# One normalising product per chunk and an eighth weight merge per attention chunk, in a layer of attention and merged experts on eight cores

## The chip, the cores and the metric

The kernel runs on the 8 cores of one Trainium2 chip. Each core computes 2048 tokens of one of four batches (two cores share a batch) and all cores run the same program, with nothing sent between them. The metric is device time in microseconds (us) of the slowest core. Engines are named as the profile names them: PE (TensorE), DVE (VectorE), ACT (ScalarE), POOL (GpSimd), SP (SyncE).

## The reference, cut to what matters

```
xn  = layernorm(x)                                  # x: 4 x 4096 x 1024
q, k = rms(xn @ wq) * q_norm_w, rms(xn @ wk) * k_norm_w     # rms over all 1024 columns
v    = xn @ wv                                      # 8 heads of 128
att  = softmax(q k^T / sqrt(128) + alibi, window of 16 back) v @ wo
g    = mean over tokens of gate(xn)                 # 8 numbers per batch
mW1  = W1 + sum_e g[e] * TW1[e];  mW2 = W2 + sum_e g[e] * TW2[e]
ffn  = gelu(xn @ mW1^T + mb1) @ mW2^T + mb2         # 1024 -> 4096 -> 1024
out  = x + att + ffn
```

Nine matrices W1, TW1[0..7] and nine W2, TW2[0..7] are read once by each core, in float32.

## The kernel before

**Stages.** First x is normalised and the gate g is computed (to about 152 us in the profiled execution). Then the attention stage runs ten chunks of 208 tokens (the last has 176), i = 0 to 9, software pipelined over eleven passes of one loop: pass i projects Q, K and V of chunk i and finishes the softmax of chunk i-1, in two halves j = 0 and 1. Then F1 (L412: the first ffn matrix and the gelu) and F2 (L427: the second one, with the output projection wo).

**The weight stream.** The 18 weight matrices come from HBM as transfers of 1 MB (1.0486 million bytes, 128 x 2048 float32), issued by SP into a ring of four slots (L199 to L209). A slot is filled again when the merge that read it is done. **Merge m** (L463) is one DVE instruction on 128 x 2048 elements: with g = m // 8 and e = m % 8 it adds g[e] * TW[e] to group g. A merge with e = 0 reads two transfers, so eight merges read nine. The seventh in a group writes to acc, the eighth (e = 7) writes the merged weights in bf16 to a slot of m1 (groups 0 to 15, for F1) or m2 (groups 16 to 31, for F2). Merges 0 to 263 are executed in order. F1 group g needs merge 8g+7. Merges whose slot in m1 is used again wait for the F1 group that read it (semaphore t_f1, L472).

**The attention stage on each engine.** Every engine executes its own list in the order in which the code is written. DVE (L584): in pass i it executes seven merges (PER_IT) and between them, for chunk i-1, `rowmax` (L554, two reductions from PSUM) and `normalise` (L563, reciprocal and a product) of both halves, and for chunk i `norm` of Q and of K (L574), eight instructions each, one for a head. ACT: `exps` (L735), `raws` (L713: for a pair of heads a copy of the projection to float32, and its squares to bf16), `rms` (L723: Ln and Exp give 1/rms as a 128 x tokens tile rbq or rbk), `putp`, `putv`, `puty`. PE: `scores` (L308, waits for norm Q and norm K of its chunk), `proj`, `sumsq` (L328), `ptrans`, `vproj`, `pv`. POOL writes each chunk's result y to HBM (yd, 416 KB). All projections share four PSUM banks that ACT empties.

Of the kernel before, what the change touches and what calls it, by code (L numbers as in the profile page):

```python
# [28 lines left out]
SLOTS = 9  # L29
PER_IT = 7  # L30
# [22 lines left out]
def build_program():  # L53
# [80 lines left out]
    sqq = take(NQ).rearrange("p (h t) -> p h t", t=QW)  # L134
    sqk = take(NK).rearrange("p (h t) -> p h t", t=QW + WIN)
# [8 lines left out]
    assert o <= 106 * KB  # L144
    m1 = [zb(106 + 4 * s, 2048) for s in range(SLOTS)]
    m1v = [m.rearrange("p (k f) -> p k f", f=256) for m in m1]
    u = zb(0, 65536).rearrange("p (f t) -> p f t", t=OWN)
# [761 lines left out]
```

## Time and profile before

Median 1192.67 us of 3 runs (1192.61 to 1194.68). The profiled execution took 1192.7 us; its slowest core (5) has a span of 1190.8 us from the first to the last instruction, the others 1174.8 to 1189.1 us.

| view, core 5 | what it shows |
|---|---|
| PE | 919.6 us busy, 77% of the span |
| DVE | 800.5 us, 67% |
| ACT | 373.9 us, 31% |
| DMA | 358.43 MB, 301 GB/s over the span; SP's queue (weights and x) 324.03 MB |
| merges (L485) | 198 + 33 + 33 instructions, 452.4 + 75.4 + 75.3 us |
| norm Q and K (L580) | 160 instructions, 57.8 us |

An engine's share over the whole span says little here, since the stages have different limits: a change in the attention stage has to be read from the windows of that stage, and from what the weight stream does behind it. "DMA share" is the mean busy share of the core's 16 DMA engines.

### The profile page before, as it was taken

To read this page: it belongs to the slowest core of one execution; us is meant where nothing else is said; L and a number is where in the kernel's file an instruction comes from. 1 tells how busy PE (TensorE), PEld (TensorE's weight loads), DVE (VectorE), ACT (ScalarE), POOL (GpSimd) and SP (SyncE) were. 2 spreads that over 40 slices of the span, in tenths; PEclk is the share of its full clock that TensorE was granted. 3 is DMA by queue.
4 is the path that set the end of the run, shared out by engine and by line. 5 is a ranking of instruction groups with operands and counts; after the bars stand their busy time and mean duration, and the time that the engine had idled before them with its cause. 6 is when DMAs were issued, how large, how long until landed. Compare 5 with 4: busy or idle time off the path is not lost.

```text
span 1190.8 us, 15251 instructions; the slowest of 8 cores (1174.8 to 1190.8 us)
## 1 busy us (share of the span) xinstructions
PE 919.6 (77%) x5362; PEld 508.5 (43%) x5362; DVE 800.5 (67%) x689; ACT 373.9 (31%) x955; POOL 15.3 (1%) x26
## 2 busy tenths in 40 slices
PE   4899997888888867999999956756737383757567
PEld 2455486676776743444444422322213131323222
DVE  4836088999988998666666636656565566656574
ACT  5666546666666663434433300000000000000000
POOL 0000000000000000000000000000000000000000
PEclk9999999999999997999999978887858697878878
DMA  9898369989998999999999999999999999999995
GB/s 300 265 203 222 102 202 313 301 262 310 302 297 297 301 310 322 329 333 339 332 343 329 334 331 329 333 324 314 326 331 319 336 316 334 327 316 337 312 291 214
DMA packets 54938, 358.43 MB, mean 301 GB/s; under 512 B 6512, under 2 KB 6672, under 8 KB 16592
## 3 DMA queue, kind: packets, MB, share of 16 engines
q1 hardware_dynamic: 46512, 324.03, 82.0%
q0 software_dynamic: 2992, 16.78, 6.4%
q10 hardware_dynamic: 5360, 16.65, 4.2%
q8 instruction: 44, 0.72, 0.3%
q14 instruction: 30, 0.25, 0.1%
HBM read 353.25 MB, written 12.58 MB: 307 GB/s over the span
## 4 chain that ended last, share of the span: by engine, by line
DMA 54%; DVE 23%; PE 12%; issue 7%; ACT 3%; SPq 1%; DVEq 0%; ACTq 0%
DMA ring_s<-ws 50%; DVE acc_s L485 14%; PE bank L282 8%; DVE Z_s L580 4%; DVE Z_s L485 2%; ACT Z_s L741 2%; DMA ring_s<-x 2%; DMA ring_s<-wl 2%; PE bank L304 2%; PE bank L257 1%; PE bank L458 1%; DVE nmax_s L559 1%; SPq L195 0%; DVE lnst_s L499 0%; DVE Z_s L625 0%
## 5 line engine op out<-in xcount | busy, mean ns | idle before, releaser
L485 DVE SCALAR_TENSOR_TENSOR acc_s<-ring_s,gbc_s,acc_s 128x2048 f32<-128x2048 f32 (+1 forms) x198 | 452.4, 2285 | 165.4 <-DMA ring_s<-ws 155.0
L438 PE MATMUL bank<-Z_s 128*128 128x512 bf16 x992 | 248.1, 417 | 172.6 <-DVE Z_s L485 171.6
L438 PEld LDWEIGHTS bank<-Z_s 128*128 128x128 bf16 x992 | 103.4, 105 | 317.1 <-issue 221.7
L422 PE MATMUL bank<-xnT_s,Z_s 128*128 128x512 bf16 x1024 | 222.9, 381 | 0.0
L422 PEld LDWEIGHTS bank<-xnT_s,Z_s 128*128 128x128 bf16 x1024 | 100.6, 98 | 121.9 <-issue 2.2
L485 DVE SCALAR_TENSOR_TENSOR acc_s<-ring_s,gbc_s 128x2048 f32<-128x2048 f32 (+1 forms) x33 | 75.4, 2286 | 98.4 <-DMA ring_s<-ws 95.0
L304 PE MATMUL bank<-xnT_s,Z_s 128*128 128x208 bf16 (+3 forms) x1280 | 126.7, 261 | 1.2 <-ACT Z_s L720 1.1
L803 ACT ACTIVATE Z_s<-bank,cf_s 128x512 bf16<-128x512 f32 x128 | 87.0, 689 | 122.7 <-PE bank L422 122.7
L304 PEld LDWEIGHTS bank<-xnT_s,Z_s 128*128 128x128 bf16 x1280 | 120.2, 101 | 3.2 <-issue 1.9
L485 DVE SCALAR_TENSOR_TENSOR Z_s<-ring_s,gbc_s,acc_s 128x2048 bf16<-128x2048 f32 (+1 forms) x33 | 75.3, 2283 | 13.6 <-DMA ring_s<-ws 10.4
L741 ACT ACTIVATE Z_s<-bank,nmax_s 104x120 bf16<-104x120 f32 (+1 forms) x160 | 55.0, 369 | 78.4 <-DVE nmax_s L559 78.4
L354 PE MATMUL bank<-Z_s,xnT_s 128*120 128x512 bf16 (+1 forms) x320 | 74.0, 380 | 1.0 <-ACT Z_s L720 1.0
L450 PE MATMUL bank<-xnT_s,Z_s 128*128 128x512 bf16 x256 | 58.8, 390 | 13.6 <-DMA Z_s<-wo 13.6
L580 DVE SCALAR_TENSOR_TENSOR Z_s<-Z_s,cf_s 128x208 bf16<-128x208 f32 (+3 forms) x160 | 57.8, 433 | 16.0 <-ACT Z_s L733 16.0
L282 PE MATMUL bank<-xnT_s,Z_s 128*128 128x512 bf16 x256 | 61.9, 396 | 4.6 <-ACT xnT_s L661 4.6
L499 DVE BATCH_NORM_STATS2 lnst_s<-ring_s 128x6 f32<-128x512 f32 x64 | 40.2, 670 | 28.5 <-DMA ring_s<-x 28.5
L282 PE MATMUL bank<-Z_s 128*128 128x512 bf16 x256 | 57.7, 379 | 0.0
L694 ACT ACTIVATE Z_s<-bank,cf_s 128x512 bf16<-128x512 f32 x64 | 43.9, 686 | 39.9 <-PE bank L282 39.5
L354 PEld LDWEIGHTS bank<-Z_s,xnT_s 128*120 128x120 bf16 (+1 forms) x320 | 40.6, 132 | 23.1 <-issue 1.2
L719 ACT ACTIVATE Z_s<-bank 128x416 f32<-128x416 f32 (+3 forms) x80 | 45.0, 562 | 5.4 <-PE bank L304 5.4
L720 ACT ACTIVATE Z_s<-bank 128x416 bf16<-128x416 f32 (+3 forms) x80 | 45.6, 571 | 0.0
L450 PEld LDWEIGHTS bank<-xnT_s,Z_s 128*128 128x128 bf16 x256 | 25.5, 100 | 45.8 <-issue 17.1
(66 smaller groups left out, 530.8 us busy)
## 6 DMA issues: line engine op xcount, KB each, us to landing
ring_s<-ws SPq DMA_DIRECT2D x279, 1024.0 KB, 10.2
ring_s<-x SPq DMA_DIRECT2D x15, 1024.0 KB, 13.4
ring_s<-wl SPq DMA_DIRECT2D x18, 512.0 KB, 6.1
Z_s<-gw SPq DMA_DIRECT2D x8, 512.0 KB, 15.3
xnT_s<-yd POOLq DMA_DIRECT2D x1, 4096.0 KB, 23.0
yd<-Z_s POOLq DMA_DIRECT2D x9, 416.0 KB, 7.1
cb_s<-xoT ACTq DMA_DIRECT2D x7, 512.0 KB, 15.4
Z_s<-xoT ACTq DMA_DIRECT2D x7, 512.0 KB, 10.8
```

Of the source, the lines that this page charges most:

```text
L282: mm = tensor.matmul(bank[n % 4], gw1[:, ot, kt, :], rhs, start=(kt == 0), stop=(kt == 7))
L304: mm = tensor.matmul(ps[:, hh * N:(hh + 1) * N], w[:, kt, h * 128:(h + 1) * 128], xnT3[:, kt, c0:c0 + N], start=(kt == 0), stop=(kt == 7))
L354: mm = tensor.matmul(ps[0:bk, :], xnT3[:, kt, c0:c0 + bk], wv[:, kt, hf * 512:(hf + 1) * 512], start=(kt == 0), stop=(kt == 7))
L422: mm = tensor.matmul(bank[(n + 4) % 8], m1v[g % SLOTS][:, kt, ft * 128:(ft + 1) * 128], xnT3[:, kt, WIN + tb * 512:WIN + (tb + 1) * 512], ...
L438: mm = tensor.matmul(ps, m2v[k % 2][:, ft, :], u[:, 16 * half + ft, tb * 512:(tb + 1) * 512], start=(half == 0 and ft == 0), stop=(half == ...
L450: mm = tensor.matmul(bank[4 * (c % 2) + tb], wo[:, kt, :], yT3[:, kt, tb * 512:(tb + 1) * 512], start=False, stop=False)
L485: vector.scalar_tensor_tensor(dst, slot(k)[:, w], gbc[:, e:e + 1], slot(k - 1)[:, w] if e == 0 else acc[:, w], op0=ALU.mult, op1=ALU.add). ...
L580: ins = vector.scalar_tensor_tensor(dst[:, h, 0:N], raw[:, h, 0:N], w[:, h:h + 1], rb[:, 0:N], op0=ALU.mult, op1=ALU.mult)
L719: scalar.activation(raw[:, 2 * pr:2 * pr + 2, 0:N], ps, AF.Copy)
L720: scalar.activation(sq[:, 2 * pr:2 * pr + 2, 0:N], ps, AF.Square, scale=1.0 / 32.0).then_inc(a_un, 1)
L741: ins = scalar.activation(pB[j][0:bq, h, 0:bk], sB[h // 4][0:bq, h % 4, 0:bk], AF.Exp, bias=nmax[0:bq, 8 * j + h:8 * j + h + 1], accum_out ...
L803: scalar.activation(u[:, ft, tb * 512:(tb + 1) * 512], bank[(n + 4) % 8], AF.Gelu_apprx_tanh, bias=mb1[:, ft:ft + 1]).then_inc(a_gl, 1)
```

## The change

Five edits, all in or around the attention stage.

1. `norm`: the eight per-head instructions (raw x weight x 1/rms) become one `tensor_tensor` of 128 x 8 x N float32 elements (N = 208 for Q, 224 for K) by rbq or rbk, read eight times over, to bf16. The norm weights move: qwc * kwc is formed once (qkw, a new small DVE instruction behind the load of the constants), and ACT multiplies K's copy by it, now one instruction per head (128 x 224, scale from a per-partition column) in place of one per pair.
2. The squares of Q and K share six rotating buffers of two heads, and V has three rotating buffers in place of two times two.
3. The space goes to a tenth slot of m1 (`SLOTS`), with a table PLACE for where the slots lie; m2 uses the slots 8 and 9.
4. `PER_IT` = 8: every pass executes eight merges, the last one seven, so 87 merges are in the attention stage's list, where 77 were.
5. The order of DVE's list in a pass is written anew.

```
-SLOTS = 9
-PER_IT = 7
+SLOTS = 10
+PER_IT = 8
+PLACE = (2, 3, 4, 5, 6, 7, 0, 1, 8, 9)
...
-    sqq = take(NQ).rearrange("p (h t) -> p h t", t=QW)
-    sqk = take(NK).rearrange("p (h t) -> p h t", t=QW + WIN)
+    sqs = [take(2 * (QW + WIN)).rearrange("p (h t) -> p h t", t=QW + WIN) for _ in range(6)]
...
-    vB = [[take(1024) for _ in range(2)] for _ in range(2)]
+    vB = [take(1024) for _ in range(3)]
...
-    m2 = [m1[8], m1[7]]
+    m2 = [m1[8], m1[9]]
...
             if e == 7 and 16 <= g < 18:
-                vector.wait_ge(t_f1, 8 * (24 - g) + 8)
+                vector.wait_ge(t_f1, 8 * (g - 8) + 8)
...
+        vector.tensor_tensor(qkw, qwc, kwc, op=ALU.mult).then_inc(v_w, 1)
...
-            for h in range(8):
-                ins = vector.scalar_tensor_tensor(dst[:, h, 0:N], raw[:, h, 0:N], w[:, h:h + 1],
-                                                  rb[:, 0:N], op0=ALU.mult, op1=ALU.mult)
-            ins.then_inc(done, 1)
+            vector.tensor_tensor(dst[:, :, 0:N], raw[:, :, 0:N],
+                                 rb[:, 0:N].unsqueeze(1).to_broadcast([128, 8, N]),
+                                 op=ALU.mult).then_inc(done, 1)
...
             merge(m)
-            if i:
-                normalise(i - 1, 0)
-            merge(m + 1)
-            if i:
-                rowmax(i - 1, 1)
-            merge(m + 2)
-            if i < NCH:
-                norm(i, 0)
-            if i:
-                normalise(i - 1, 1)
+            merge(m + 1)
+            merge(m + 2)
+            if i:
+                rowmax(i - 1, 1)
+                normalise(i - 1, 0)
             merge(m + 3)
             merge(m + 4)
             if i < NCH:
+                norm(i, 0)
+            if i:
+                normalise(i - 1, 1)
+            merge(m + 5)
+            if i < NCH:
                 norm(i, 1)
-            merge(m + 5)
             merge(m + 6)
+            if i < NCH:
+                merge(m + 7)
...
-        for m in range(PER_IT * (NCH + 1), 264):
+        for m in range(PER_IT * (NCH + 1) - 1, 264):
...
+            if which:
+                for hh in range(2):
+                    h = 2 * pr + hh
+                    scalar.activation(raw[:, h, 0:N], ps[:, hh, :], AF.Copy, scale=qkw[:, h:h + 1])
+            else:
+                scalar.activation(raw[:, 2 * pr:2 * pr + 2, 0:N], ps, AF.Copy)
+            scalar.activation(sq[:, :, 0:N], ps, AF.Square,
+                              scale=1.0 / 32.0).then_inc(a_un, 1)
```

**DVE, one pass of the attention stage.** A row is one instruction (or several alike) with its line, what it writes and reads, and the semaphores it waits for: d_ring is a transfer of the weight stream, t_s the scores from PE, a_ex the exponentials and a_rb the 1/rms from ACT. Before, from the first rowmax of pass 2:

```order
L559 TENSOR_REDUCE nmax_s<-bank 104x4 [waits t_s] x2
L485 SCALAR_TENSOR_TENSOR acc_s<-ring_s,gbc_s,acc_s 128x2048 [waits d_ring0,v_mg]
L568 RECIPROCAL zsum_s<-zsum_s 104x8 [waits a_ex]
L570 TENSOR_TENSOR Z_s<-Z_s,zsum_s 104x960 [waits v_rz]
L485 SCALAR_TENSOR_TENSOR Z_s<-ring_s,gbc_s,acc_s 128x2048 [waits d_ring1,v_mg]
L559 TENSOR_REDUCE nmax_s<-bank 104x4 [waits t_s] x2
L485 SCALAR_TENSOR_TENSOR acc_s<-ring_s,gbc_s 128x2048 [waits d_ring2,d_ring3,v_mg]
L580 SCALAR_TENSOR_TENSOR Z_s<-Z_s,cf_s 128x208 [waits a_rb]
L580 SCALAR_TENSOR_TENSOR Z_s<-Z_s,cf_s 128x208 x7
L568 RECIPROCAL zsum_s<-zsum_s 104x8 [waits a_ex]
L570 TENSOR_TENSOR Z_s<-Z_s,zsum_s 104x960 [waits v_rz]
L485 SCALAR_TENSOR_TENSOR acc_s<-ring_s,gbc_s,acc_s 128x2048 [waits d_ring0,v_mg]
```

and the changed kernel, from the same place:

```order
L562 TENSOR_REDUCE nmax_s<-bank 104x4 [waits t_s] x2
L487 SCALAR_TENSOR_TENSOR acc_s<-ring_s,gbc_s 128x2048 [waits d_ring2,d_ring3,v_mg]
L487 SCALAR_TENSOR_TENSOR acc_s<-ring_s,gbc_s,acc_s 128x2048 [waits d_ring0,v_mg]
L487 SCALAR_TENSOR_TENSOR acc_s<-ring_s,gbc_s,acc_s 128x2048 [waits d_ring1,v_mg]
L562 TENSOR_REDUCE nmax_s<-bank 104x4 [waits t_s] x2
L571 RECIPROCAL zsum_s<-zsum_s 104x8 [waits a_ex]
L573 TENSOR_TENSOR Z_s<-Z_s,zsum_s 104x960 [waits v_rz]
L487 SCALAR_TENSOR_TENSOR acc_s<-ring_s,gbc_s,acc_s 128x2048 [waits d_ring2,v_mg]
L487 SCALAR_TENSOR_TENSOR acc_s<-ring_s,gbc_s,acc_s 128x2048 [waits d_ring3,v_mg]
L582 TENSOR_TENSOR Z_s<-Z_s 128x1664 [waits a_rb]
L571 RECIPROCAL zsum_s<-zsum_s 104x8 [waits a_ex]
L573 TENSOR_TENSOR Z_s<-Z_s,zsum_s 104x960 [waits v_rz]
```

Between the first rowmax and the second stood two merges and a normalise, now three merges; norm Q stood directly behind one merge after the second rowmax, now two merges and a normalise stand between; and norm Q is one row of 128 x 1664.

**DVE, the end of the attention stage's list.** The last two of the sixteen small instructions that merge the biases, and the merges after them. Before:

```order
L609 SCALAR_TENSOR_TENSOR cf_s<-cf_s,gbc_s 128x32 [waits v_mb]
L613 SCALAR_TENSOR_TENSOR cf_s<-cf_s,gbc_s 128x8 [waits v_mb]
L485 SCALAR_TENSOR_TENSOR acc_s<-ring_s,gbc_s,acc_s 128x2048 [waits d_ring3,v_mg]
L485 SCALAR_TENSOR_TENSOR acc_s<-ring_s,gbc_s,acc_s 128x2048 [waits d_ring0,v_mg]
L485 SCALAR_TENSOR_TENSOR Z_s<-ring_s,gbc_s,acc_s 128x2048 [waits d_ring1,v_mg,t_f1]
```

and in the changed kernel:

```order
L612 SCALAR_TENSOR_TENSOR cf_s<-cf_s,gbc_s 128x32 [waits v_mb]
L616 SCALAR_TENSOR_TENSOR cf_s<-cf_s,gbc_s 128x8 [waits v_mb]
L487 SCALAR_TENSOR_TENSOR Z_s<-ring_s,gbc_s,acc_s 128x2048 [waits d_ring2,v_mg,t_f1]
L487 SCALAR_TENSOR_TENSOR acc_s<-ring_s,gbc_s 128x2048 [waits d_ring3,d_ring0,v_mg]
L487 SCALAR_TENSOR_TENSOR acc_s<-ring_s,gbc_s,acc_s 128x2048 [waits d_ring1,v_mg]
```

The first merge that waits for F1 (t_f1, the end of F1 group 0) was merge 79, the third behind the biases; it is now merge 87, the first behind them.

**ACT, K's copies of one chunk.** Before, the first pair of heads, the rms of Q, and the second pair:

```order
L719 ACTIVATE Z_s<-bank 128x448 [waits t_un,v_k]
L720 ACTIVATE Z_s<-bank 128x448
L728 ACTIVATE Z_s<-bank 128x208 [waits t_ss]
L733 ACTIVATE Z_s<-Z_s 128x208 [waits a_rl]
L719 ACTIVATE Z_s<-bank 128x448 [waits t_un]
```

and in the changed kernel:

```order
L728 ACTIVATE Z_s<-bank,cf_s 128x224 [waits t_un,v_k]
L728 ACTIVATE Z_s<-bank,cf_s 128x224
L731 ACTIVATE Z_s<-bank 128x448
L739 ACTIVATE Z_s<-bank 128x208 [waits t_ss]
L744 ACTIVATE Z_s<-Z_s 128x208 [waits a_rl]
L728 ACTIVATE Z_s<-bank,cf_s 128x224 [waits t_un]
```

One copy of 448 columns has become two of 224, each with a scale column; the squares and the place of the rms are as before.

## Rows read from the trace of the kernel before

All rows are of core 5; times are us from the start of its span.

**Rows 1.** The chain that ended last, its shares of the span by line

```profile
DMA ring_s<-ws 50%; DVE acc_s L485 14%; PE bank L282 8%; DVE Z_s L580 4%; DVE Z_s L485 2%; ACT Z_s L741 2%; DMA ring_s<-x 2%; DMA ring_s<-wl 2%; PE bank L304 2%; PE bank L257 1%; PE bank L458 1%; DVE nmax_s L559 1%; SPq L195 0%; DVE lnst_s L499 0%; DVE Z_s L625 0%
```

**Rows 2.** Windows: engines' busy us, then TensorE's granted clock, DMA share, GB/s

```profile
157.00:165.00 8.00, 8.00 (x88) 8.00 (x86) 7.84 (x11) 5.40 (x12) 0.00 (x0) 1.00 0.69 207
200.00:434.40 234.40, 198.96 (x1824) 166.32 (x1823) 213.03 (x249) 152.63 (x497) 6.85 (x8) 0.97 0.91 297
...
500.00:650.00 150.00, 150.00 (x697) 67.99 (x696) 99.53 (x43) 59.55 (x88) 0.00 (x0) 1.00 1.00 335
```

**Rows 3.** Waits, 200 to 434.4: us in total, times, longest

```profile
PE bank L318 <- DVE Z_s L580: 16.2, 8, 2.1
...
DVE Z_s L580 <- ACT Z_s L733: 14.2, 8, 1.8
...
DVE acc_s L485 <- DMA ring_s<-ws: 1.9, 3, 0.8
```

**Rows 4.** Timeline of DVE, one pass: start, us, instruction, idle before

```profile
287.78 2.98 DVE L580 SCALAR_TENSOR_TENSOR Z_s<-Z_s,cf_s 128x224 bf16<-128x224 f32 x8
...
302.93 1.22 DVE L559 TENSOR_REDUCE nmax_s<-bank 104x4 f32<-104x480 f32 x2
304.07 2.34 DVE L485 SCALAR_TENSOR_TENSOR acc_s<-ring_s,gbc_s,acc_s 128x2048 f32<-128x2048 f32 x1
308.21 2.86 DVE L580 SCALAR_TENSOR_TENSOR Z_s<-Z_s,cf_s 128x208 bf16<-128x208 f32 x8 [1.80 <-ACT Z_s L733]
310.98 0.20 DVE L568 RECIPROCAL zsum_s<-zsum_s 104x8 f32<-104x8 f32 x1
311.28 1.16 DVE L570 TENSOR_TENSOR Z_s<-Z_s,zsum_s 104x960 bf16<-104x960 bf16 x1
312.36 2.35 DVE L485 SCALAR_TENSOR_TENSOR acc_s<-ring_s,gbc_s,acc_s 128x2048 f32<-128x2048 f32 x1
314.81 2.35 DVE L485 SCALAR_TENSOR_TENSOR Z_s<-ring_s,gbc_s,acc_s 128x2048 bf16<-128x2048 f32 x1
317.08 2.98 DVE L580 SCALAR_TENSOR_TENSOR Z_s<-Z_s,cf_s 128x224 bf16<-128x224 f32 x8
```

**Rows 5.** Timeline of ACT: the last instruction of K's rms in that pass

```profile
312.54 0.39 ACT L731 ACTIVATE Z_s<-Z_s 128x224 f32<-128x224 f32 x1
```

**Rows 6.** Groups of ACT, one pass (287.7 to 317): count, busy us, mean ns, idle

```profile
L741 ACT ACTIVATE Z_s<-bank,nmax_s 104x120 bf16<-104x120 f32 x16 | 5.5, 373 | 7.5 <-DVE nmax_s L559 7.5
...
L719 ACT ACTIVATE Z_s<-bank 128x448 f32<-128x448 f32 x4 | 2.3, 564 | 0.0
```

**Rows 7.** DMA queues, 200 to 434.4: packets, MB, share of 16 engines

```profile
q1 hardware_dynamic: 9049, 65.88, 86.0%
q0 software_dynamic: 1024, 3.41, 4.2%
```

**Rows 8.** Timeline of DVE: a merge and norm K in pass 0, norm K in pass 9

```profile
167.37 2.35 DVE L485 SCALAR_TENSOR_TENSOR acc_s<-ring_s,gbc_s,acc_s 128x2048 f32<-128x2048 f32 x1 [0.47 <-DMA ring_s<-ws]
169.64 2.98 DVE L580 SCALAR_TENSOR_TENSOR Z_s<-Z_s,cf_s 128x224 bf16<-128x224 f32 x8
...
435.36 2.71 DVE L580 SCALAR_TENSOR_TENSOR Z_s<-Z_s,cf_s 128x192 bf16<-128x192 f32 x8
```

**Rows 9.** Timeline of DVE: the last normalise, and merge 151

```profile
454.29 1.02 DVE L570 TENSOR_TENSOR Z_s<-Z_s,zsum_s 88x832 bf16<-88x832 bf16 x1
...
748.65 2.35 DVE L485 SCALAR_TENSOR_TENSOR Z_s<-ring_s,gbc_s,acc_s 128x2048 bf16<-128x2048 f32 x1 [0.19 <-DVE acc_s L485]
```

**Rows 10.** Timeline of PE: the first matmuls of F1, the first of F2

```profile
458.05 42.26 PE L422 MATMUL bank<-xnT_s,Z_s 128*128 128x512 bf16 x187
...
681.90 13.97 PE L438 MATMUL bank<-Z_s 128*128 128x512 bf16 x64 [0.93 <-ACT Z_s L803]
```

**Rows 11.** Window of F1's first 4 us, columns as in the second group

```profile
458.00:462.00 4.00, 4.00 (x15) 1.49 (x13) 3.23 (x2) 0.82 (x2) 0.85 (x1) 0.55 1.01 295
```

More of the change, by code:

```diff
@@ L100, in build_program @@
     lnst = sbuf("lnst_s", (128, 2 * 36), F32)
+    qkw = qwc
     nmax = sbuf("nmax_s", (128, 16), F32)
@@ L143, in build_program @@
     yB = [take(NQ).rearrange("p (h t) -> p h t", t=QW) for _ in range(2)]
-    assert o <= 106 * KB
-    m1 = [zb(106 + 4 * s, 2048) for s in range(SLOTS)]
+    assert o <= 102 * KB
+    m1 = [zb(102 + 4 * PLACE[s], 2048) for s in range(SLOTS)]
     m1v = [m.rearrange("p (k f) -> p k f", f=256) for m in m1]
     u = zb(0, 65536).rearrange("p (f t) -> p f t", t=OWN)
-    m2 = [m1[8], m1[7]]
+    m2 = [m1[8], m1[9]]
     xo = [cb[:, 0:2048].bitcast(F32), zf(130, 1024)]
@@ L175, in build_program @@
                          "v_mg", "v_ev")]
+    v_w = sem("v_w")
     def slot(k):
@@ L330, in sumsq @@
             N = chunk(i)[1] + (WIN if which else 0)
-            sq = sqk if which else sqq
             tensor.wait_ge(a_un, UN[("K" if which else "Q", i, 3)] + 1)
@@ L335, in sumsq @@
             for h in range(8):
-                mm = tensor.matmul(ssp[:, 0:N], onesbf, sq[:, h, 0:N], start=(h == 0), stop=(h == 7))
+                sq = sqs[(8 * i + 4 * which + h // 2) % 6]
+                mm = tensor.matmul(ssp[:, 0:N], onesbf, sq[:, h % 2, 0:N], start=(h == 0), stop=(h == 7))
             mm.then_inc(t_ss, 1)
@@ L575, in norm @@
             N = chunk(i)[1] + (WIN if which else 0)
-            raw, w, rb, dst, done = ((rawk, kwc, rbk, kT[i % 2], v_k) if which
-                                     else (rawq, qwc, rbq, qT[i % 2], v_q))
+            raw, rb, dst, done = ((rawk, rbk, kT[i % 2], v_k) if which
+                                  else (rawq, rbq, qT[i % 2], v_q))
             vector.wait_ge(a_rb, 2 * i + which + 1)
-            for h in range(8):
-                ins = vector.scalar_tensor_tensor(dst[:, h, 0:N], raw[:, h, 0:N], w[:, h:h + 1],
-                                                  rb[:, 0:N], op0=ALU.mult, op1=ALU.mult)
-            ins.then_inc(done, 1)
+            vector.tensor_tensor(dst[:, :, 0:N], raw[:, :, 0:N],
+                                 rb[:, 0:N].unsqueeze(1).to_broadcast([128, 8, N]),
+                                 op=ALU.mult).then_inc(done, 1)
         for i in range(NCH + 1):
@@ L588, in vector_prog @@
             merge(m)
-            if i:
-                normalise(i - 1, 0)
             merge(m + 1)
+            merge(m + 2)
             if i:
                 rowmax(i - 1, 1)
-            merge(m + 2)
+                normalise(i - 1, 0)
+            merge(m + 3)
+            merge(m + 4)
             if i < NCH:
@@ L715, in raws @@
             ps = unit(("K" if which else "Q", i, pr))[:, 0:2 * N].rearrange("p (h t) -> p h t", t=N)
-            raw, sq = (rawk, sqk) if which else (rawq, sqq)
+            raw = rawk if which else rawq
+            sq = sqs[(8 * i + 4 * which + pr) % 6]
             if i and pr == 0:
                 scalar.wait_ge(v_k if which else v_q, i)
-            scalar.activation(raw[:, 2 * pr:2 * pr + 2, 0:N], ps, AF.Copy)
-            scalar.activation(sq[:, 2 * pr:2 * pr + 2, 0:N], ps, AF.Square,
+            if i == 0 and which and pr == 0:
+                scalar.wait_ge(v_w, 1)
+            if which:
[5 more added lines that the diff above has]
+            scalar.activation(sq[:, :, 0:N], ps, AF.Square,
                               scale=1.0 / 32.0).then_inc(a_un, 1)
```

6 lines of the change are left out of this document (2 added, 4 removed).

## Prediction

> **What bounds the kernel now.** I read the chain of work first [rows 1]. Half of it is the weight stream (DMA ring_s<-ws 50%), and the next entry is the merges that wait for it. So the question for any edit is what the weight stream does at that moment. The windows answer it by stage [rows 2]. From 500 to 650 us (F1) the 16 DMA engines are busy all the time (share 1.00) at 335 GB/s: the stream itself is the limit, and merges take what it delivers. From 200 to 434.4 us (eight attention passes) the share is 0.91 at 297 GB/s while DVE is busy 213.03 of 234.4 us. There the waits [rows 3] show merges waiting for a transfer three times, 1.9 us in all: the data is there, DVE is late. A ring slot is free only when its merge is done, so a late DVE leaves DMA engines idle, and what is not streamed there is streamed later at full share, where it costs its whole time. The attention stage is therefore bound by DVE, everything behind it by the stream. The idle stream time is 0.09 x 234.4 = 21.1 us plus, at the start, 0.31 x 8 = 2.5 us [rows 2]: 23.6 us, about the most that a change of DVE's work here can win.
>
> **One DVE pass before.** From norm K to norm K is 317.08 - 287.78 = 29.3 us [rows 4]. Starts of neighbours give the prices: two merges 317.08 - 312.36 = 4.72, so 2.36 each; a rowmax 1.14; a normalise 312.36 - 310.98 = 1.38; norm Q 310.98 - 308.21 = 2.77; norm K 2.9. Seven merges, two rowmax, two normalise and two norms are 16.5 + 2.3 + 2.8 + 5.7 = 27.3 us; the other 2 us are waits, of which 1.80 us stand before norm Q, for Q's rms from ACT [rows 3, 4].
>
> **Edit 1, the norms.** The trace has no product of this size in float32, so I bound it: the 960-element product takes 1.08 us to the next start (311.28 to 312.36), a merge of 2048 elements 2.36 [rows 4]. A line through both gives 1.91 us for 1664 elements and 2.06 for 1792, 3.97 together; the cost can't be below 960-element pace (1.87 and 2.02), and if the broadcast operand made it as slow as the eight instructions it would stay at 5.7. I take 3.97, since the merge is nearest in size and type. DVE gains 1.7 us per pass.
>
> **Edit 5, the order.** Norm Q came 5.3 us after the start of the second rowmax (302.93 to 308.21) and had to wait; a rowmax, a normalise and two merges now stand between, 7.2 us, so the 1.80 us wait goes. What is late next is K. K's rms ended 312.93 - 302.93 = 10.0 us after that rowmax [rows 4, 5]; norm K now follows it by 1.14 + 1.38 + 4.72 + 1.91 + 1.38 + 2.36 = 12.9 us, so ACT has 2.9 us to spare. Its new K copies take part of it: one 564 ns copy per pair becomes two, each between 373 ns (120 columns with a per-partition operand) and 564 [rows 6], so 0.2 to 0.6 us per pair and 0.7 to 2.3 us per chunk, within 2.9. Behind norm K stand two merges before the next rowmax, as now, so PE's wait for norm K (2.1 us each time) [rows 3] stays beside them. Hidden, all of it; without the cover it would cost up to its own 2.3 us per pass.
>
> **Edit 4, the eighth merge.** A pass has 18.9 + 2.3 + 2.8 + 4.0 = 28.0 us of DVE work. The stream now has nine transfers per pass. In the attention stage 65.88 MB took 86.0% of 234.4 us [rows 7]: 201.6 us for 63 transfers (1.0486 MB each), 3.20 us per transfer; eight stores of y took 4.2%, 1.2 us each. So a pass needs 9 x 3.20 + 1.2 = 30.0 us of the DMA engines: more than DVE's 28.0, and the stream becomes the bound. At F1's 335 GB/s it would be 9 x 3.13 + 1.2 = 29.4; if the rate stayed at 297 GB/s, 9.86 MB would take 33.2. I take 30.0 at a share of 0.99, 30.3 us. The mean pass before was 29.5: from the end of norm K in pass 0 (172.6) to that in pass 9 (438.1), 265.5 us for nine [rows 8].
>
> **The sum**, as a shift of the stream:
> - At the end of norm K of pass 9, 78 merges are done (68 before). Ten merges are 11.25 transfers; at 335 GB/s that is 35.2 us of F1's time: -35.2.
> - Nine passes longer by 0.8: +7.2.
> - Pass 0: the sixth merge now stands before norm K. The fifth waited for its transfer and started at 167.37 [rows 8]; the sixth can start 3.2 later, at 170.6, ends at 172.9, and norm K at 175.0, not 172.6: +2.4.
> - Merge 87 waits for F1 group 0 right behind the attention stage. Norm K of pass 9 ends at 438.1 + 2.4 + 7.2 = 447.7. Merges 78 to 84 read eight transfers, 25.6 us: 473.3. The last normalise follows (1.3), and F1 began 2.7 us after its end (455.31 to 458.05) [rows 9, 10]: F1 starts at 477, 19 us later than before. Group 0 is 64 matmuls, 215 ns each at full clock [rows 2]; in F1's first 4 us only 15 ran, at a granted clock of 0.55 [rows 11], so about 15.5 us: merge 87 at 493. Merge 86's transfer lands at 479.7, three more are in flight and a fourth follows into its slot: the stream has work until 492.5. It then idles about 0.5 us and needs a start: +2.
> - F1 and F2: F1 ends 19 us later (681.9 to 701) and F2's first half (14 us) at 715 [rows 10], where merge 151 is released. Its data came at 748.65 [rows 9] and will come some 24 us earlier, 725: no wait. Edits 2 and 3 cost nothing of their own: a rotating buffer is written again only behind the rms or pv that read it, which ACT's and PE's order has put in front anyway.
>
> -35.2 + 7.2 + 2.4 + 2 = -23.6 us, as much as the idle stream time above; a second way to the same size. The profiled execution took 1192.7 us (span 1190.8 and 1.9 around it), the median of the runs is 1192.67, so the sum holds for both: 1169. I put 1169.5, since a share of 0.99 in every pass is at the favourable end.
>
> **The rivals.**
> - *F1's gate costs more.* If TensorE stays at half of its clock for the whole of group 0 (64 x 430 = 27.5 us), merge 87 comes 12 us later with the ring full: 1181. For it: PE is idle in most of the last pass, and 0.55 was the clock there [rows 11]. Against: the mean from 500 on is 1.00 [rows 2].
> - *The stream is faster than I think*, at 335 GB/s in the attention stage: pass 29.4 to 29.6, gain 30: 1163.
> - *DVE stays the bound.* If nine transfers took less than DVE's 28.0 us, a pass would shrink by 1.5, and the gain would be 35.2 + 13.5 - 4.4 = 44 us: 1148. It needs a rate over 352 GB/s. No long stretch of the trace shows one; the highest is 335 at share 1.00 [rows 2]. The Trainium skill (HBM Reference, Specifications) gives about 358 GB/s as the effective rate per core, an estimate of 27.6 us for 9.86 MB, by which this would be the outcome; the measured 335 at full share disagrees, and the measurement decides.
> - *Slower: the rate is capped where it is.* If 297 GB/s is what transfers reach beside the attention's own traffic, the extra merge only stretches each pass to 33.2 us. Then -35.2 + 9 x 3.7 + 4.4 = +2.5: 1195. It decides from 32.9 us per pass. For it: it is the mean rate over eight passes. Against: the share is 0.91 and merges hardly wait [rows 2, 3].
>
> **How the numbers follow.** Forecast 0.67 (its own range 1162 to 1177, from passes of 29.6 to 31); gate 0.13; DVE-bound 0.04; capped rate 0.10, about half of it within 0.2%; a wait that I overlooked and that ends in 1177 to 1190, 0.06. 0.2% (2.4 us) is about what a measurement of this kernel can tell from no change. Faster 0.89, same 0.05, slower 0.06. Range 1160 to 1185: below lie the DVE-bound case and part of the fast stream, above the capped rate.
>
> **What would show it.** Right: in a window over eight passes a DMA share near 1.0 and 320 GB/s or more, DVE near 0.92 busy, merges waiting for ring_s<-ws in nearly every pass, no wait before norm Q, one product of about 2 us for each norm, passes of 30 us; merge 87 some 10 to 15 us of DVE idle behind the biases, released by F1; F1 beginning near 477. Wrong: passes over 31.5 us with a share still near 0.9; a wait of norm K for K's rms; a long idle stream at merge 87 or at merge 151.

## The result, and the profile after

The changed kernel takes 1187.85 us (median of 15 runs, 1179.98 to 1234.53), the kernel before 1195.38 us in the same place (15 runs, 1191.58 to 1216.51). The ratio is 0.992 with a 95% interval of 0.9895 to 0.9945: 9.5 us (6.6 to 12.6) faster, not 23. Ratios here compare undisturbed executions on the same chip, since the median of before alone, over its undisturbed executions, went from 1194 to 1206 us over the chips used below.

The page of the changed kernel is that of its slowest core, 3 (span 1183.0 us; before: core 5, 1190.8). The mean span over the eight cores fell from 1183.9 to 1172.8 us, by 11.0. The chain that ended last, shares of the span by line; DMA had 50% in [rows 1]:

```profile
DMA ring_s<-ws 56%; DVE acc_s L487 13%; PE bank L284 9%; DVE Z_s L487 4%; DMA ring_s<-wl 2%; PE bank L424 1%; DVE nmax_s L562 1%; PE bank L259 1%; PE bank L460 1%; DMA ring_s<-x 1%; DVE lnst_s L501 1%; DVE Z_s L582 1%; DVE Z_s L514 0%; ACT xnT_s L664 0%; ACT Z_s L697 0%
```

The norms (Z_s L580 before, L582 now) fell from 4% to 1%, and the stream rose from 50% to 56%. Windows of core 3 (columns as in [rows 2]), first by stage, then 4 us each behind the attention stage:

```profile
200.00:434.40 234.40, 198.03 (x1744) 159.85 (x1743) 205.03 (x137) 153.40 (x500) 6.85 (x8) 0.93 0.98 319
...
470.00:500.00 30.00, 19.73 (x97) 9.61 (x98) 17.63 (x27) 11.86 (x30) 0.85 (x1) 0.69 0.78 271
500.00:650.00 150.00, 150.00 (x697) 68.00 (x696) 101.12 (x43) 59.77 (x87) 0.00 (x0) 1.00 0.96 326
...
482.00:486.00 4.00, 3.20 (x14) 1.43 (x15) 3.90 (x7) 1.48 (x3) 0.85 (x1) 0.50 1.07 295
486.00:490.00 4.00, 4.00 (x13) 1.52 (x12) 2.16 (x13) 1.69 (x2) 0.00 (x0) 0.64 0.94 379
490.00:494.00 4.00, 4.00 (x20) 1.86 (x19) 0.00 (x0) 2.23 (x4) 0.00 (x0) 1.00 0.86 352
494.00:498.00 4.00, 4.00 (x20) 1.76 (x18) 0.00 (x0) 1.37 (x2) 0.00 (x0) 1.00 0.01 2
498.00:502.00 4.00, 4.00 (x20) 1.84 (x19) 1.79 (x1) 1.44 (x3) 0.00 (x0) 1.00 0.00 0
502.00:506.00 4.00, 4.00 (x21) 1.76 (x19) 3.79 (x3) 1.92 (x3) 0.00 (x0) 1.00 0.28 84
```

In the attention stage the share rose from 0.91 to 0.98, near the 0.99 that was forecast. What is new is the hole: from 494 to 502 us the 16 DMA engines move next to nothing (2 and 0 GB/s), in the very stage behind it that had a share of 1.00. The waits of DVE from 200 to 434.4 us have one row left, against three transfers waited for and eight waits of norm Q in [rows 3]:

```profile
DVE acc_s L487 <- DMA ring_s<-ws: 25.1, 15, 2.8
```

DVE's timeline: norm K of pass 0, parts of two passes, and the end of the stage (start, us, instruction, idle before):

```profile
173.71 2.02 DVE L582 TENSOR_TENSOR Z_s<-Z_s 128x1792 bf16<-128x1792 f32 x1
...
293.38 1.88 DVE L582 TENSOR_TENSOR Z_s<-Z_s 128x1664 bf16<-128x1664 f32 x1
295.18 0.20 DVE L571 RECIPROCAL zsum_s<-zsum_s 104x8 f32<-104x8 f32 x1
...
298.81 2.02 DVE L582 TENSOR_TENSOR Z_s<-Z_s 128x1792 bf16<-128x1792 f32 x1
300.75 2.34 DVE L487 SCALAR_TENSOR_TENSOR acc_s<-ring_s,gbc_s,acc_s 128x2048 f32<-128x2048 f32 x1
...
314.70 2.35 DVE L487 SCALAR_TENSOR_TENSOR acc_s<-ring_s,gbc_s,acc_s 128x2048 f32<-128x2048 f32 x1 [1.61 <-DMA ring_s<-ws]
...
329.63 2.02 DVE L582 TENSOR_TENSOR Z_s<-Z_s 128x1792 bf16<-128x1792 f32 x1
...
454.15 1.75 DVE L582 TENSOR_TENSOR Z_s<-Z_s 128x1536 bf16<-128x1536 f32 x1
...
474.62 4.80 DVE L487 SCALAR_TENSOR_TENSOR acc_s<-ring_s,gbc_s,acc_s 128x2048 f32<-128x2048 f32 x2
...
479.63 1.02 DVE L573 TENSOR_TENSOR Z_s<-Z_s,zsum_s 88x832 bf16<-88x832 bf16 x1
480.58 4.80 DVE L487 SCALAR_TENSOR_TENSOR acc_s<-ring_s,gbc_s,acc_s 128x2048 f32<-128x2048 f32 x2
...
500.21 2.35 DVE L487 SCALAR_TENSOR_TENSOR Z_s<-ring_s,gbc_s,acc_s 128x2048 bf16<-128x2048 f32 x1 [12.05 <-PE bank L424]
```

The rows of two instructions at 474.62 and 480.58 are merges 83 to 86. The norms are products of 1.80 and 1.94 us from start to start (295.18 - 293.38, 300.75 - 298.81). No norm waits. A pass (norm K to norm K, 329.63 - 298.81) is 30.8 us. The last row is merge 87: DVE stands 12.05 us for PE's L424, which is F1's group 0. PE's timeline, the start of F1 and the first half of F2's first columns, 25 and 26 us later than in [rows 10], on another core (F1 begins 23 us later in the mean over the cores):

```profile
483.50 16.83 PE L424 MATMUL bank<-xnT_s,Z_s 128*128 128x512 bf16 x65
...
708.24 13.97 PE L440 MATMUL bank<-Z_s 128*128 128x512 bf16 x64 [0.93 <-ACT Z_s L814]
```

DMA queues, 200 to 434.4 us (columns as in [rows 7]):

```profile
q1 hardware_dynamic: 9782, 71.22, 93.5%
q0 software_dynamic: 949, 3.20, 3.8%
```

How much earlier a merge starts than before, mean over the eight cores, read from each core's timeline:

| merge | 67 | 78 | 86 | 87 | 100 | 127 | 199 | 263 |
|---|---|---|---|---|---|---|---|---|
| us earlier | 22.3 | 19.3 | 19.6 | 6.1 | 10.5 | 9.7 | 9.5 | 9.9 |

The whole forecast gain is nearly there at merge 86. One instruction later 13.5 us of it are gone; 4 come back by merge 100, while DVE catches up, and 10 us remain to the end.

### The profile page after: what moved, and what is told of

The parts are those of the page before. It is cut to its first block, busy times and chain, and to the rows that moved or that the text cites. A ratio compares the mean times of both kernels' runs of the same rounds, so it can differ in the third digit from the quotient of the medians.

```text
span 1183.0 us, 15152 instructions; the slowest of 8 cores (1156.8 to 1183.0 us)
## 1 busy us (share of the span) xinstructions
PE 923.8 (78%) x5362; PEld 511.0 (43%) x5362; DVE 780.3 (66%) x550; ACT 384.1 (32%) x995; POOL 15.3 (1%) x26
## 4 chain that ended last, share of the span: by engine, by line
DMA 58%; DVE 21%; PE 12%; issue 7%; ACT 1%; DVEq 0%; SPq 0%; ACTq 0%
DMA ring_s<-ws 56%; DVE acc_s L487 13%; PE bank L284 9%; DVE Z_s L487 4%; DMA ring_s<-wl 2%; PE bank L424 1%; DVE nmax_s L562 1%; PE bank L259 1%; PE bank L460 1%; DMA ring_s<-x 1%; DVE lnst_s L501 1%; DVE Z_s L582 1%; DVE Z_s L514 0%; ACT xnT_s L664 0%; ACT Z_s L697 0%
## 5 line engine op out<-in xcount | busy, mean ns | idle before, releaser
L440 PE MATMUL bank<-Z_s 128*128 128x512 bf16 x992 | 240.3, 408 | 144.1 <-DVE Z_s L487 143.1
L424 PE MATMUL bank<-xnT_s,Z_s 128*128 128x512 bf16 x1024 | 223.8, 382 | 0.0
L424 PEld LDWEIGHTS bank<-xnT_s,Z_s 128*128 128x128 bf16 x1024 | 100.7, 98 | 122.7 <-issue 3.6
L306 PE MATMUL bank<-xnT_s,Z_s 128*128 128x208 bf16 (+3 forms) x1280 | 123.6, 257 | 1.2 <-ACT Z_s L731 1.1
L306 PEld LDWEIGHTS bank<-xnT_s,Z_s 128*128 128x128 bf16 x1280 | 117.5, 99 | 2.7 <-issue 1.9
L356 PE MATMUL bank<-Z_s,xnT_s 128*120 128x512 bf16 (+1 forms) x320 | 87.4, 429 | 11.7 <-ACT Z_s L731 11.7
L356 PEld LDWEIGHTS bank<-Z_s,xnT_s 128*120 128x120 bf16 (+1 forms) x320 | 45.7, 149 | 40.5 <-issue 22.5
L284 PE MATMUL bank<-Z_s 128*128 128x512 bf16 x256 | 57.7, 379 | 0.0
L452 PEld LDWEIGHTS bank<-xnT_s,Z_s 128*128 128x128 bf16 x256 | 25.7, 101 | 49.5 <-issue 21.0
L348 PE MATMUL bank<-cb_s,Z_s 104*120 104x104 bf16 (+1 forms) x160 | 13.5, 235 | 33.5 <-DVE Z_s L573 33.5
L284 PEld LDWEIGHTS bank<-xnT_s,Z_s 128*128 128x128 bf16 x256 | 24.9, 101 | 32.7 <-issue 8.6
## 6 DMA issues: line engine op xcount, KB each, us to landing
ring_s<-x SPq DMA_DIRECT2D x15, 1024.0 KB, 16.7
xnT_s<-yd POOLq DMA_DIRECT2D x1, 4096.0 KB, 23.6
```

Source lines behind the costliest of these rows:

```text
L284: mm = tensor.matmul(bank[n % 4], gw1[:, ot, kt, :], rhs, start=(kt == 0), stop=(kt == 7))
L306: mm = tensor.matmul(ps[:, hh * N:(hh + 1) * N], w[:, kt, h * 128:(h + 1) * 128], xnT3[:, kt, c0:c0 + N], start=(kt == 0), stop=(kt == 7))
L356: mm = tensor.matmul(ps[0:bk, :], xnT3[:, kt, c0:c0 + bk], wv[:, kt, hf * 512:(hf + 1) * 512], start=(kt == 0), stop=(kt == 7))
L424: mm = tensor.matmul(bank[(n + 4) % 8], m1v[g % SLOTS][:, kt, ft * 128:(ft + 1) * 128], xnT3[:, kt, WIN + tb * 512:WIN + (tb + 1) * 512], ...
L440: mm = tensor.matmul(ps, m2v[k % 2][:, ft, :], u[:, 16 * half + ft, tb * 512:(tb + 1) * 512], start=(half == 0 and ft == 0), stop=(half == ...
L452: mm = tensor.matmul(bank[4 * (c % 2) + tb], wo[:, kt, :], yT3[:, kt, tb * 512:(tb + 1) * 512], start=False, stop=False)
```

## The experiments

At first the rivals were: **A**, the stop at merge 87 is the loss; **B**, rate and bytes of the stream over the whole kernel set the time, and the stop is made up elsewhere; **C**, the eighth merge is what wins in the attention stage. **D** came from the first four runs: the stream is full with seven merges already, and the eighth only makes the stage longer, so that F1 begins late and stops the stream.

This table is for reading across. All but the ratios are means over the eight cores of the profiled run: share and rate of the stream from 200 to 400 us, the start of F1, the gap ahead of merge 87 (with eight merges 2.7 us of it are the bias instructions that stand there), and the stream's idle time from 485 to 510 us (25 us times 1 minus the share).

| kernel | ratio to before, 95% | share, GB/s | F1 at | gap 87 | idle |
|---|---|---|---|---|---|
| before | 1 | 0.90, 298 | 455.6 | 0.4 | 0.1 |
| changed (e8) | 0.9901, 0.9878 to 0.9924 | 0.98, 322 | 478.9 | 14.0 | 9.0 |
| changed (e14) | 0.9965, 0.9939 to 0.9990 | 0.99, 317 | 483.1 | 13.8 | 8.9 |
| twelve slots (e12) | 0.9898, 0.9867 to 0.9929 | 0.99, 320 | 481.9 | 2.7 | 0.2 |
| last pass (e13) | 0.9892, 0.9851 to 0.9933 | 0.98, 318 | 473.2 | 3.2 | 0 |
| seven merges (e10) | 0.9835, 0.9802 to 0.9868 | 0.98, 322 | 442.7 | 0.7 | 0 |
| norms alone (e5) | 0.9857, 0.9787 to 0.9928 | 0.96, 314 | 441.7 | 0.6 | 0 |
| order alone (e7) | 0.9940, 0.9916 to 0.9963 | 0.95, 308 | 453.2 | 0.9 | 0.1 |
| norms and order (e11) | 0.9858, 0.9832 to 0.9885 | 0.98, 319 | 445.5 | 0.7 | 0.2 |
| old order, eight (e4) | 0.9922, 0.9901 to 0.9942 | 0.96, 313 | 479.6 | 7.0 | 2.7 |
| six merges (e6) | 0.9954, 0.9938 to 0.9971 | 0.92, 298 | 424.5 | 0.7 | 0.1 |

**Two more slots (e1).** m1 gets two slots in the space of raw Q and raw K, which are dead by merge 87.

```
+MSLOT = (0, 1, 2, 3, 4, 5, 6, 7, 8, 9, 10, 11, 0, 1, 3, 5)
+    m1 += [zb(88, 2048), zb(96, 2048)]
-            if e == 7 and SLOTS <= g < 16:
-                vector.wait_ge(t_f1, 8 * (g - SLOTS) + 8)
+            if e == 7 and 12 <= g < 16:
+                vector.wait_ge(t_f1, 8 * MSLOT[g] + 8)
```

> The changed kernel with two more slots for merged first weights, laid where raw Q and raw K are dead by then, so that merges 87 and 95 wait for no matmul of F1. Theory A (the change gains about 20 us up to the end of the attention stage and gives about 10 of them back at merge 87, which waits 12 us for F1's group 0 with the ring full): merge 87 follows merge 86 at once or after its transfer, the stream's pause of 8 to 10 us behind 490 us is gone, and the kernel takes about 1178 us, 9 less than the changed kernel, 0.985 of before. Theory B (the stream's bytes and rate over the whole kernel set the time, and the pause is made up elsewhere): the wait goes but the time stays within 3 us of the changed kernel, 0.992 of before.

**Another order in the last pass (e2).** It has no norms, so both halves can be finished early.

```
+            if i == NCH:
+                rowmax(i - 1, 0)
+                merge(m)
+                rowmax(i - 1, 1)
+                normalise(i - 1, 0)
+                merge(m + 1)
+                normalise(i - 1, 1)
+                for k in range(2, 7):
+                    merge(m + k)
+                break
```

> The changed kernel with another DVE order in the last attention pass alone (no norms are left there): rowmax 0, a merge, rowmax 1, normalise 0, a merge, normalise 1, then five merges. The last normalise stands five merges earlier, F1 begins 7 to 12 us sooner, and group 0 is done when merge 87 has its data. Theory A: DVE's wait ahead of merge 87 shrinks from 12 us to under 5 and the kernel gains 7 to 10 us over the changed kernel, about 1178 us, 0.985 of before. Theory B: within 3 us of the changed kernel. If F1's matmuls run slower because they start while the ring is still feeding, the wait shrinks by less.

**Seven merges (e3)**, all else as changed.

```
-PER_IT = 8
+PER_IT = 7
-            if i < NCH:
-                merge(m + 7)
```

> The changed kernel with seven merges per pass in place of eight (77 in the attention stage). A pass then needs eight transfers and a store, 27 us of the stream at the changed kernel's pace, and about 25.6 us of DVE. Theory A: passes of 27 to 28 us (31.1 with eight), the stream busy in them at a share of 0.97 or more, F1 begins 30 us sooner, merge 87 comes well behind group 0 and waits for its data alone: about 1177 us, 0.985 of before. If the eighth merge is what wins (theory C), passes stay near 29 us with the stream at 0.92, and the time goes back to 1192.

**The norms alone (e5)**: edit 1 in the kernel before.

> The kernel before with one edit alone: each norm is one product, with K's weights folded into the copies of raw K. Order, slots and the seven merges stay. DVE's part of a pass falls by 1.7 us. Theory A: the stream at full share allows a pass of 27 us; norm Q's wait of 1.8 us may grow by part of what the norms save, so passes of 27.5 to 28.5 us (29.5 before), 10 to 17 us in all: 1176 to 1183 us, 0.985 to 0.992 of before. If the wait for Q's rms takes the whole gain back, 1190 us.

These four ran on one chip whose times were spread widely: e1 0.9873 (0.979 to 0.9957), e2 0.9896 (0.9805 to 0.9987), e3 0.9759 (0.9649 to 0.987, from two executions), e5 in the table. e1 and e2 did remove the stop, but their time was undecided between A and B. e3 decided against C at once, here in the profile of its second run (e10, below): windows of core 7, and F1's first matmul and merge 87 from its timeline.

```profile
200.00:434.40 234.40, 206.21 (x1891) 171.15 (x1889) 212.04 (x146) 168.31 (x553) 7.69 (x9) 0.94 0.98 320
...
485.00:510.00 25.00, 25.00 (x118) 11.31 (x116) 16.70 (x8) 10.09 (x15) 0.00 (x0) 1.00 1.00 333
```

```profile
445.60 4.69 PE L424 MATMUL bank<-xnT_s,Z_s 128*128 128x512 bf16 x14
```

```profile
485.45 2.35 DVE L487 SCALAR_TENSOR_TENSOR Z_s<-ring_s,gbc_s,acc_s 128x2048 bf16<-128x2048 f32 x1 [0.21 <-PE bank L424]
```

The stream moves 320 GB/s in the stage, as with eight merges (319); so by the clock merges come equally early (merge 78 starts at 451 us in both, mean over the cores), but the eleven passes are over 36 us sooner, F1 begins at 442.7, and merge 87 has its data as its slot comes free. In e5 the shorter norms alone fill more than half of what e10 fills (the stream's idle time from 200 to 400 us falls from 19.7 to 8.8, in e10 to 5.0, mean over the cores). DVE's waits from 200 to 434.4 us on its core 6 show that norm Q stands as long as in [rows 3], since nothing moved it:

```profile
DVE Z_s L582 <- ACT Z_s L742: 14.7, 8, 2.0
DVE acc_s L487 <- DMA ring_s<-ws: 4.0, 7, 0.8
```

**The changed kernel again (e8), six merges (e6), the order alone (e7), the old order (e4)**, on one chip. e6 is e3 with PER_IT = 6 and without merge(m + 6); e7 is the kernel before with the changed kernel's order of the same seven merges; e4 is the changed kernel with the order of before, and merge(m + 7) at its end.

> The changed kernel itself, as the partner of the other runs of this group on the same chip. All theories: 0.992 of before (1188 us), mean core span about 11 us under that of before, merge 87 some 14 us late on average over the cores.

> The changed kernel with six merges per pass in place of eight (66 in the attention stage, none behind norm K but one). Theory D (formed from the runs with more slots and with seven merges: the stream is already full at seven merges, the eighth only stretches the stage and delays F1 and F2, whose gates at merges 87 and 151 then stop the stream): if six still fill the stream (a pass of seven transfers and a store is 24 us, DVE's part 23 us, PE and ACT permitting), the time is that of the run with seven merges, within 4 us, about 0.976 of before. If DVE's gaps or PE's chain set a pass of 26 us or more, the stream runs at 0.92 or less in the stage and the kernel loses 10 us or more against seven merges, 0.985 or above. Theory A (only the wait at merge 87 costs) has no reason for a loss or gain either.

> The kernel before with the new DVE order alone (seven merges, eight instructions per norm, its nine slots). DVE's work stays 27.3 us per pass and norm Q's wait of 1.8 us goes. Expected: passes near 27.7 us with a stream share of 0.95, as good as the run with the product norms alone in the old order: 12 us of mean core span, 0.986 of before. A rival: the order only moves the wait (norm K for K's rms, or PE for norm K), the share stays 0.91 and the time that of before.

> The changed kernel with the old DVE order (the eighth merge at the pass's end). DVE has 28.0 us of work and up to 2 us of wait before norm Q in a pass; the stream needs 30.8 to 31. Theories A and D: the wait lies beside the stream's, the time is that of the changed kernel within 3 us. A rival (the order is what fills the stream): a wait before norm Q in every pass, a share of 0.95 or less and a time 6 us or more above.

e7: the order alone takes norm Q's wait away and is worth 0.6% (the expected 1.4% is outside its interval, though the share came out at 0.95, as expected). DVE's only row of waits, core 0, 200 to 434.4 us:

```profile
DVE acc_s L485 <- DMA ring_s<-ws: 13.0, 10, 2.2
```

Behind the stage merge 79 stands 6.0 us in the mean for F1's group 0, with nine slots the first merge of this kind, and the stream idles 1.2 us from 470 to 485 where before had 0.1. With the shorter norms the order adds nothing that shows: e5 without it has 0.9857, e11 with it 0.9858, on two chips.

e4: with eight merges the old order costs little, as A and D said (0.9922 against 0.9901, intervals overlapping): norm Q's wait is back, beside merges that wait for the stream (DVE's waits, core 3, 200 to 434.4 us), and DVE reaches merge 87 later (merge 86 starts at 486.5, not 478.4), so that less of its wait is left. What the stream doesn't lose at merge 87 it has lost in the stage (10.1 us idle from 200 to 470 in place of 3.7):

```profile
DVE acc_s L487 <- DMA ring_s<-ws: 18.1, 11, 4.3
DVE Z_s L582 <- ACT Z_s L745: 13.0, 7, 2.0
```

e6 gains least: 0.9954, against 0.9901 with eight merges on the same chip. Six merges no longer fill the stream, and DVE waits for PE's scores (core 4, waits and window):

```profile
DVE nmax_s L562 <- PE bank L325: 16.1, 9, 2.2
```

```profile
200.00:434.40 234.40, 204.82 (x1930) 170.99 (x1928) 207.50 (x163) 176.21 (x578) 8.55 (x10) 0.96 0.92 298
```

So the number of merges has its best value in between: with six the stream starves in the stage, with eight F1 is late. (Seven ran on another chip, in e10; the kernel before took the same time on both, 1194.7 and 1194.5 us.)

**F1 held back (e9), seven merges again (e10), norms and order alone (e11)**, on one chip. e9 is e3 with one more wait; e11 is e5 with the new order (nine slots, old buffers).

```
         tensor.wait_ge(a_rb, 2 * NCH)
+        tensor.wait_ge(v_mg, 87)
         for g in range(16):
```

> The kernel of seven merges with one wait added: TensorE begins F1 only when merge 86 is done, as it does in the changed kernel by its place. Nothing else differs from the run with seven merges: same bytes, same passes, same DVE order. Theory D (the eighth merge costs because it puts F1 36 us later): F1 begins near 479, merge 87 waits 14 us, merge 151 some more, and the time goes from that of seven merges back to that of the changed kernel, 8 to 10 us, 0.990 of before. If it stays within 3 us of the run with seven merges, a late F1 is free and the eighth merge costs in some other way.

> The changed kernel with seven merges per pass once more, now beside its partners on one chip: mean core span 19 to 20 us under that of before, 0.983 of before, 8 us under the changed kernel.

> The kernel before with the product norms and the new order, seven merges, and nothing else: nine slots, the old V buffers and squares. Theory D: passes as in the run with seven merges and ten slots, stream share 0.98. Merge 79 now waits for F1's group 0, which is done near 458, against 454 for its data: up to 4 us of wait there, covered in part by the ring. So 0.983 to 0.987 of before, and ten slots and rotating buffers are worth 0 to 4 us with seven merges.

e9 is the test of D, and D holds: 0.9926 (0.9899 to 0.9953) against 0.9835 (0.9802 to 0.9868), 11 us for a late F1 alone. It is a harder stop than that of the changed kernel: F1 begins at 484.2 in the mean, 5 us later, and from 470 to 650 us the stream idles 13.9 us, against 10.0 in the changed kernel and 0.8 in e10. PE's and DVE's timelines on its core 4, F1's first matmuls and merges 86 and 87:

```profile
483.10 23.24 PE L425 MATMUL bank<-xnT_s,Z_s 128*128 128x512 bf16 x95 [37.23 <-DVE acc_s L488]
```

```profile
480.50 2.35 DVE L488 SCALAR_TENSOR_TENSOR acc_s<-ring_s,gbc_s,acc_s 128x2048 f32<-128x2048 f32 x1 [0.98 <-DMA ring_s<-ws]
499.76 2.35 DVE L488 SCALAR_TENSOR_TENSOR Z_s<-ring_s,gbc_s,acc_s 128x2048 bf16<-128x2048 f32 x1 [16.91 <-PE bank L425]
```

e11 shows the same gate one group earlier. Its passes are those of e10, but with nine slots merge 79 needs F1's group 0, and waits (core 3):

```profile
464.65 2.35 DVE L487 SCALAR_TENSOR_TENSOR Z_s<-ring_s,gbc_s,acc_s 128x2048 bf16<-128x2048 f32 x1 [5.31 <-PE bank L424]
```

Its ratio, 0.9858, is 2.7 us above e10's; the intervals overlap, so what the tenth slot is worth there (0 to 4 us were expected) is not settled.

**The stop's price (e12, e13, e14)**: e1, e2 and the changed kernel once more, on one chip.

> Twelve slots with eight merges once more, beside the changed kernel on one chip. By the stream's idle time in the first profile (9.3 us less between 485 and 510 us, 3 to 4 more behind 650 us, mostly where DVE's first two output additions wait for F2) the gain over the changed kernel should be 2 to 5 us: 0.986 to 0.988 of before if the changed kernel gives 0.990. Theory A in its first form (the wait at merge 87 is the whole loss) asks for 9 us: 0.982.

> The other DVE order in the last pass once more, beside the changed kernel. F1 begins 7 to 9 us sooner than in the changed kernel, relative to the first merges. By the idle time of the first profile (none at merge 87, none of note behind it) the gain is 5 to 7 us, 0.984 to 0.986 of before; theory A in its first form 9 us, 0.982.

> The changed kernel beside its two variants: 0.990 to 0.992 of before, mean core span 11 to 12 us under that of before.

Against the changed kernel, 0.9965 on this chip (it was worse than expected here), the twelve slots give 0.9898 and the other last pass 0.9892: 0.7% each, 8 to 9 us of 1206: more than the 2 to 7 that the first profiles' idle time let expect, and what A asked for. Two different ways to take the stop away give the same gain, so the stop is lost time. In e12 (core 2: window, and merges 86 and 87 of DVE) F1 is as late as in the changed kernel, and the stream goes on all the same:

```profile
485.00:510.00 25.00, 24.87 (x106) 11.02 (x108) 18.09 (x23) 10.34 (x15) 0.86 (x1) 0.93 1.00 315
```

```profile
484.98 2.35 DVE L489 SCALAR_TENSOR_TENSOR acc_s<-ring_s,gbc_s,acc_s 128x2048 f32<-128x2048 f32 x1 [0.91 <-DMA ring_s<-ws]
...
490.04 2.35 DVE L489 SCALAR_TENSOR_TENSOR Z_s<-ring_s,gbc_s,acc_s 128x2048 bf16<-128x2048 f32 x1
```

In e13 (core 4, PE and DVE) the last normalise ends at 472.6, F1 begins 3.2 us behind it, and no idle time stands ahead of merge 87:

```profile
475.87 14.78 PE L424 MATMUL bank<-xnT_s,Z_s 128*128 128x512 bf16 x62 [0.35 <-issue]
```

```profile
471.61 1.02 DVE L573 TENSOR_TENSOR Z_s<-Z_s,zsum_s 88x832 bf16<-88x832 bf16 x1
...
492.16 2.35 DVE L487 SCALAR_TENSOR_TENSOR Z_s<-ring_s,gbc_s,acc_s 128x2048 bf16<-128x2048 f32 x1
```

**The best version** is e10, the changed kernel with seven merges: 0.9835 of before (1174.7 us in the mean where before has 1194.3), below the changed kernel's 0.9901 and 0.992 with intervals apart. The two never ran side by side on one chip, and the changed kernel's own ratio moved by 0.006 between chips, so the size of the step (8 to 10 us) is less sure than e9 against e10, which shared a chip.

## Why the prediction was wrong

Sign and first cause were right: DVE bound the attention stage, its shorter pass let the stream fill, and the gain is the stream's idle time. The accounts close on it. Mean over the cores, before left the stream idle for 23.9 us from 200 to 470 us; the changed kernel leaves 3.7 us there and 9.3 at merge 87; 23.9 - 13.0 = 10.9 us (10.3 if the shares are not rounded to two decimals), and the mean span fell by 11.0.

Of the 12.6 us between the forecast shift of 23.6 and these 11.0, longer passes are 6.4, pass 0 is -0.6, and the stop at merge 87 is 6.8. (The time, which the slowest core sets, fell by 9.5.)

The steps, as the prediction put them:

- **The norms**: 1.91 and 2.06 us were forecast, 1.80 and 1.94 came. Right, though both lie below the floor that the prediction took from the 960-element product (1.87 and 2.02): that pace is no floor.
- **The order**: norm Q's wait went and K's rms made no wait. Right; e7 shows it by itself. That its worth ends once the stream is full is what e4 shows.
- **The eighth merge, -35.2 with passes 0.8 us longer, +7.2**: the mechanism (the stream becomes the bound) was right, a size was off. From the end of norm K in pass 0 to that in pass 9 a pass was 29.25 us before and 30.76 now, mean over the cores: 1.5 longer, +13.6. Transfers took what was assumed (71.22 MB in 93.5% of 234.4 us is 3.23 us for each of 67.9, 3.20 forecast), but the mean pass of all cores was shorter before than that of the page (29.5), and the little more per transfer and a share of 0.986 in the mean, not 0.99, make a pass 0.4 us longer than the 30.3 forecast. With pass 0 (+1.8, forecast +2.4), -35.2 + 13.6 + 1.8 = -19.8: the 19.6 us of merge 86 in the table above.
- **Merge 87, +2: the step that failed.** It was forecast that the stream has work until 492.5, that the gate opens at 493 and that the ring idles 0.5 us and needs a start. Core 3 had work for the stream until 493.4 (0.86 of the window from 490), near the forecast; over the cores that end lies between 485.3 and 494.5, so the nearness is partly luck. But the gate opened at 500.2. By the times of the single DMA packets in the trace, mean over the cores, the last transfer ended 4.2 us ahead of merge 87 (2.8 to 5.7), not 0.5, and the next began 3.9 us behind its start: merge 87's own 2.35 us and 1.6 more (1.0 to 2.3; 2.3 on core 3). For this start, 1.5 us of the +2, the prediction had no row. The stop took 11 us on this core, 9.3 in the mean; of the sum it took 8.8, from -19.8 to -11.0.
- **Why the gate was late.** The prediction let DVE and the stream run by one clock: at the end of norm K in pass 9, 447.7, the transfer of the merge ahead of it (77) has just landed. On core 3 the stream was about there, but DVE was not: norm K ended at 455.9. In the mean over the cores that transfer had landed 8 us before norm K's end. When the stream is the bound, DVE waits for it early in a pass (14 of the 15 waits above stand at a pass's second and third merge) and is behind it for the rest, where its other work stands: merges 83 to 86 ran at 474.62 and 480.58 without a wait, their transfers had landed. Also, the last normalise was put at the landing of merge 84's transfer (473.3), without the 2.35 us of merge 84 itself. So F1 began at 483.5, not 477, and group 0 took 16.7 us (to 500.21), not 15.5. The sum compared two times, each good to a few us, and took the favourable end. A long idle stream at merge 87 was among the prediction's own signs of being wrong.
- **F1 and F2, no wait at merge 151**: right as to the gate. Merge 151 came 11.1 us earlier than before in the mean (733.0 against 744.1), not 24, but what is missing was lost at merge 87 (9.7 at merge 127). DVE stands 3.7 us there in the mean (0.4 to 12.2; 0.9 in e14), for the transfer and not for F2: on core 5, where it is longest, F2's first half ended at 710, and y's 4 MB, which are read at the end of F1, were just passing through the DMA engines:

```profile
720.75 2.35 DVE L487 SCALAR_TENSOR_TENSOR Z_s<-ring_s,gbc_s,acc_s 128x2048 bf16<-128x2048 f32 x1 [12.24 <-DMA ring_s<-ws]
```

Of the rivals, "the gate costs more" had the right place and nearly the time (1181), but not the cause: TensorE's granted clock was 0.50 from 482 to 486 and 0.64 to 490, the lower of its two levels (1.2 and 2.4 GHz) for most of F1's first 6.5 us, and 1.00 from there (windows above), so group 0 was only 1 us longer than forecast; it was late. "DVE stays the bound" needed a rate over 352 GB/s and is refuted here: at a share of 0.99 the stage moved 322 GB/s (mean over the cores). The Trainium skill (HBM Reference, Specifications) gives about 358 GB/s as the effective rate per core; this trace disagrees, with 322 here and 335 in F1 before [rows 2].

What was not asked at all was the better question: how many merges does a full stream need? 8 transfers of 3.20 us and a store of 1.2 are 26.8 us, and DVE's own part with seven merges and the shorter norms is 16.5 + 2.3 + 2.8 + 4.0 = 25.6, so seven already leave DVE waiting for the stream (27.1 us is what a pass took in e10, mean over the cores). With that sum, from the prediction's own numbers, the eighth merge gains nothing and can only delay F1. The runs say so: seven merges 0.9835, eight 0.9901, seven with F1 held back 0.9926.

Open: whether eight merges without the stop (0.9898, 0.9892) still cost something against seven (0.9835): the two ran together only on the chip with the wide spread. The stop accounts for 8 to 9 us, the later F1 of e9 with its longer stop for 11 (intervals of 5 us or so each), so no second cost of the eighth merge is shown.

## What to carry to other kernels

When one stage is sped up until the shared stream is its bound, further work put into that stage is not free: it only makes the stage longer, and whoever waits for the stage's end is late. So count first how much work just fills the stream, and stop there. And look for the next gate behind the stage (here a buffer slot that the next stage must free): price it by when it opens and by how much the ring still holds, not by how long the waiting instruction is. If the two times lie within the error of the estimate, the likely price is not zero but that error and the restart.

## What was not expected of the hardware

The same code differs by chip: the kernel before had medians of 1194.5 to 1206.2 us on the chips used, and the changed kernel 0.9901 of it on one and 0.9965 on another, intervals apart. And the stream at a share near 1 does not have one rate: 335 GB/s in F1 before [rows 2], 319 at 0.98 in the attention stage, 327 at 0.995 in F2 (changed kernel, 770 to 1130 us, mean over the cores).
